# First modulation vectors computed as columns, their weights in two loads, in an adaLN block with attention and channel mix on 8 cores

**Profile.** The page is one execution under the profiler, slowest core; times in us unless marked ns, Lnnn a source line. Parts: engine busy times, 40 slices in busy tenths (PEclk is TensorE's granted clock), DMA queues, the critical chain, the costliest instruction groups (busy, mean ns, idle before and its releaser), DMA issues.

```text
span 137.7 us, 3271 instructions; the slowest of 8 cores (133.3 to 137.7 us)
## 1 busy us (share of the span) xinstructions
PE 128.2 (93%) x1292; PEld 95.7 (70%) x1292; DVE 97.9 (71%) x189; ACT 80.1 (58%) x117; POOL 43.4 (32%) x74
## 2 busy tenths in 40 slices
PE   6889899977999989998999899999999999999991
PEld 2258688856677646765666667768778779888981
DVE  6645818895399999958889967726795463586863
ACT  6953465760229345189735944799899743515540
POOL 5493022663004511041320661399251300002000
PEclk9999999996899999999999999999999999999999
DMA  3997597940536400069106100000000000100014
GB/s 93 197 171 228 205 276 248 363 135 30 204 121 186 164 0 0 12 208 301 33 5 124 38 0 5 6 4 5 0 0 5 0 0 0 76 2 5 5 71 152
DMA packets 9870, 12.66 MB, mean 92 GB/s; under 512 B 888, under 2 KB 7552, under 8 KB 9728
## 3 DMA queue, kind: packets, MB, share of 16 engines
q1 hardware_dynamic: 9712, 12.46, 30.3%
q10 hardware_dynamic: 144, 0.00, 0.1%
HBM read 4.98 MB, written 1.05 MB: 44 GB/s over the span
## 4 chain that ended last, share of the span: by engine, by line
PE 70%; DVE 16%; DMA 8%; issue 2%; ACT 2%; POOL 1%; SPq 0%; DVEq 0%; ACTq 0%
PE ring L587 18%; PE ring L561 13%; PE ring L479 9%; DVE rmax L867 9%; PE ring L541 8%; PE ring L504 7%; PE ring L614 5%; DMA mod_sb<-mod_w 4%; DMA xin<-x 4%; DVE rmax L859 3%; PE ring L570 3%; PE ring L516 2%; PE ring L579 2%; PE ring L604 1%; ACT PT L696 1%
## 5 line engine op out<-in xcount | busy, mean ns | idle before, releaser
L696 ACT ACTIVATE PT<-ring 128x1024 f32<-128x1024 f32 x40 | 38.7, 1034 | 2.8 <-PE ring L541 2.6
L867 DVE TENSOR_REDUCE rmax<-ring 128x2 f32<-128x768 f32 (+1 forms) x32 | 32.6, 1085 | 4.1 <-PE ring L516 3.9
L1039 POOL TENSOR_SCALAR_AFFINE_SELECT PT<-PT 128x512 f32<-128x512 f32 (+1 forms) x24 | 19.0, 803 | 37.8 <-ACT PT L696 37.8
L504 PE MATMUL ring<-Ks,Qs 64*128 64x256 f32 (+3 forms) x128 | 20.8, 376 | 3.0 <-DVE rmax L859 1.6
L561 PE MATMUL ring<-PT,Va 128*32 128x256 f32 (+1 forms) x384 | 19.4, 346 | 0.1
L541 PE MATMUL ring<-Qs,Ks 64*128 64x256 f32 (+1 forms) x192 | 18.6, 304 | 0.5 <-ACT PT L696 0.2
L1046 POOL TENSOR_TENSOR rs<-nw,powers 128x2 f32<-128x2 f32 (+1 forms) x9 | 6.4, 711 | 34.4 <-DVE nw L796 34.4
L479 PE MATMUL ring<-hT,qk_sb 128*128 128x256 f32 x64 | 17.0, 418 | 0.2 <-ACT hT L662 0.2
L561 PEld LDWEIGHTS ring<-PT,Va 128*32 128x32 f32 x384 | 12.0, 109 | 6.4 <-ACT PT L696 1.0
L541 PEld LDWEIGHTS ring<-Qs,Ks 64*128 64x128 f32 x192 | 13.2, 186 | 4.0 <-issue 1.9
L504 PEld LDWEIGHTS ring<-Ks,Qs 64*128 64x128 f32 x128 | 11.0, 185 | 7.2 <-issue 4.3
(11 more groups left out here) (83 smaller groups left out, 185.1 us busy)
## 6 DMA issues: line engine op xcount, KB each, us to landing
Ks<-post_area SPq DMA_DIRECT2D x12, 256.0 KB, 3.0
Qs<-post_area SPq DMA_DIRECT2D x12, 256.0 KB, 2.7
xin<-x SPq DMA_DIRECT2D x4, 256.0 KB, 5.0
gated_w<-mod_w SPq DMA_DIRECT2D x1, 1024.0 KB, 7.6
late_sb<-late_w SPq DMA_DIRECT2D x4, 256.0 KB, 4.7
out<-post_area SPq DMA_DIRECT2D x3, 256.0 KB, 2.1
mod_sb<-mod_w SPq DMA_DIRECT2D x1, 512.0 KB, 5.9
gate_sb<-gate_rows SPq DMA_DIRECT2D x2, 256.0 KB, 4.5
```

The costliest lines, as they stand in the source:

```text
L504: mm(ring[:, banks[par], at:at + w], Qs[b][rows, n, q * P:(q + 1) * P], Ks[b][rows, n, 0:w], start=(at == 0), stop=False, skip_group_check ...
L696: fn(PT[:, k % PT_PAIRS, :, :], pair(("score", s, o, v)), ACT.Exp, scale=SCALE).then_inc(taken["act"], 1)
L867: v.tensor_reduce(out=rmax[:, s, qh, n:H:PAIRS], in_=banks[:, :, 0:(qh + 3) * P], axis=AX.X, op=ALU.max)\
L1039: g_.affine_select(out=part, in_=part, compare_op=ALU.is_ge, fill=0.0, base=0, pattern=[[0, 2], [0, heads], [1, P]], channel_multiplier=-1 ...
```

**Timings so far.**

| | before |
|---|---|
| time, median of 3 runs | 139.05 us (138.73 to 140.05) |
| profiled execution: its own time | 139.46 us |
| its span on the slowest core (3) | 137.7 us |
| spans of cores 0 to 7 | 137.4, 133.7, 136.7, 137.7, 136.5, 136.4, 135.5, 133.3 us |
| mean granted TensorE clock of cores 0 to 7 | 0.987, 0.997, 0.985, 0.988, 0.987, 0.986, 1.0, 1.0 |
| busy on core 3: PE, DVE, ACT, POOL | 128.2, 97.9, 80.1, 43.4 us |

**Reference program.**

```python
mod = (silu(c) @ wmod).reshape(16, 6, 1, 256)
sa, ca, ga, sb, cb, gb = (mod[:, i] for i in range(6))
ga, gb = (sign(g) * max(abs(g), 0.25) for g in (ga, gb))
h = layernorm(x) * (1 + ca) + sa                 # sa, ca: the first modulation vectors
q, k, v = split(h @ in_proj_weight.T)            # 16 heads of 16, 512 tokens
x = x + ga * (softmax(causal(q @ k.T / 4)) @ v @ out_proj_weight.T)
h = layernorm(x) * (1 + cb) + sb
x = x + gb * sigmoid(xr @ W_r.T) * (relu(xk @ W_k.T)**2 @ W_v.T)   # xr, xk: h mixed with the token before
```

**Patch.** The weights of sa and ca are stored so that each half of the features (c = 0, 1) is one load of 256 KB; loads 5 and 4 bring them. Per half, TensorE takes 128 weight columns as the stationary operand and the two columns of silu(c) as the moving one, and VectorE writes 0.5 times the result plus (0, 1) to modc. The step mod0 replaces mod 0 and mod_t 0; xn_t waits per half for its vectors. In the first projection of the kernel the matmuls of half 0 go ahead of those of half 1 and wait for hT's half 0 alone. Loads 1 and 9 wait for the second half of the weights, loads 2 and 3 for load 1. Five warm steps are gone and the fills of Qs and Ks stand at other places.

```diff
 SCHEDULE = """
-...; fill 0 0 2; load 5; stats1 0 0;
-warm 8; load 7; warm 9-12; silu; norm1 0 0; warm 13; mod 0; fill 1 1 0; fill 1 0 1; load 8; warm 14; fill 1 0 0;
-xn_t 0 0; mod_t 0; fill 1 1 2; warm 15-16; fill 0 0 3; warm 17-18; fill 0 0 0; warm 19; load 1; load 9; stats1 0 1;
-warm 20; load 3; norm1 0 1; proj 0 1 0; proj 0 0 0; ...
+...; fill 0 0 2; load 5; load 4;
+stats1 0 0; warm 8; load 7; warm 9-12; silu; norm1 0 0; warm 13; mod0 0; xn_t 0 0; mod0 1; masks; fill 1 1 0;
+fill 1 0 1; load 8; warm 14; fill 1 0 0; fill 1 1 2; warm 15; fill 0 0 3; fill 0 0 0; load 1; load 9; stats1 0 1;
+load 3; norm1 0 1; proj 0 1 0; proj 0 0 0; ...
...
                 elif what in (1, 9):
-                    sp.wait_ge(mod1_loaded, 16)
+                    sp.wait_ge(mod1_loaded[EC - 1], 16)
                 elif what in (2, 3):
-                    sp.wait_ge(qk_loaded[0], 16)
+                    sp.wait_ge(x_loaded[0][1], 16)
...
-                elif what == 5:
-                    sp.dma_start(mod1_sb[:, :, :], mod1_w).then_inc(mod1_loaded, 16)
+                elif what < 6:
+                    c = 5 - what
+                    sp.dma_start(mod1_sb[:, c, :, :, :], mod1_w[:, c, :, :, :]).then_inc(mod1_loaded[c], 16)
...
+            def mod0(c):                                    # TensorE
+                bankt = free_bank(("mod0", c))
+                pe.wait_ge(mod1_loaded[c], 16)
+                pe.wait_ge(silu_ready, 1)
+                for k in range(2):
+                    for e in range(EC):
+                        last = mm(bankt[:, B * k:B * (k + 1)], mod1_sb[:, c, e, k, :], sT[:, e, 0:B],
+                                  start=(e == 0), stop=(e == EC - 1))
+                last.then_inc(filled, 1)
...
             def proj(b, which, j):
                 bankt = free_bank(("proj", b, which, j))
+                pe.wait_ge(qk_loaded[which], 16)
+                if proj_at[("proj", b, which, j)] == 0:
+                    for c in range(EC):
+                        if c == EC - 1:
+                            wait_taken("xn_t", b, j)
+                        else:
+                            pe.wait_ge(first_hidden, 1)
+                        for i in range(SL):
+                            last = mm(...)
+                    last.then_inc(filled, 1)
+                    return
                 wait_taken("xn_t", b, j)
-                pe.wait_ge(qk_loaded[which], 16)
...
             def xn_t(b, j):                                 # ScalarE
-                act.wait_ge(modc_ready, 1)
-                act.wait_ge(taken["dve"], PLAN[("mod_t", 0)][2][1])
                 for c in range(EC):
+                    act.wait_ge(taken["dve"], PLAN[("mod0", c)][2][1])
                     last = fn(hT[b][:, c, ...], bankt[:, c * JQ:(c + 1) * JQ], ACT.Identity,
                               bias=modc[:, b, c:c + 1], scale=modc[:, b, EC + c:EC + c + 1])
+                    if (b, j) == (0, 0) and c == 0:
+                        last.then_inc(first_hidden, 1)
...
+            def mod0(c):                                    # VectorE
+                bankt, took = full_bank("mod0", c)
+                dve.wait_ge(unit_ready, 1)
+                v.scalar_tensor_tensor(out=modc[:, :, c:c + EC + 1:EC], in0=bankt[:, 0:2 * B].rearrange("p (k b) -> p b k", b=B),
+                                       scalar=0.5, in1=unit[:, :].unsqueeze(1).to_broadcast([P, B, 2]),
+                                       op0=ALU.mult, op1=ALU.add).then_inc(took, 1)
```

More of the change, by code:

```diff
@@ L57 @@
 SCHEDULE = """
-warm 0; fill 0 0 1; warm 1-2; fill 1 0 3; load 0; warm 3-5; fill 1 0 2; warm 6-7; fill 0 0 2; load 5; stats1 0 0;
-warm 8; load 7; warm 9-12; silu; norm1 0 0; warm 13; mod 0; fill 1 1 0; fill 1 0 1; load 8; warm 14; fill 1 0 0;
-xn_t 0 0; mod_t 0; fill 1 1 2; warm 15-16; fill 0 0 3; warm 17-18; fill 0 0 0; warm 19; load 1; load 9; stats1 0 1;
-warm 20; load 3; norm1 0 1; proj 0 1 0; proj 0 0 0; xn_t 0 1; stats1 1 0; norm1 1 0; values 0 0; load 2; proj 0 1 1;
-proj 0 0 1; stats1 1 1; stack 0 1 0; stack 0 0 0; values 0 1; load 6; stack 0 0 1; fill 0 1 3; xn_t 1 0; max 0 0;
-norm1 1 1; stack 0 1 1; max 0 1; fill 0 1 0; fill 0 1 2; max 0 2; proj 1 1 0; xn_t 1 1; max 0 3-4; gate; mod 1; max 0 5;
+warm 0; fill 0 0 1; warm 1-2; fill 1 0 3; load 0; warm 3-5; fill 1 0 2; warm 6-7; fill 0 0 2; load 5; load 4;
+stats1 0 0; warm 8; load 7; warm 9-12; silu; norm1 0 0; warm 13; mod0 0; xn_t 0 0; mod0 1; masks; fill 1 1 0;
+fill 1 0 1; load 8; warm 14; fill 1 0 0; fill 1 1 2; warm 15; fill 0 0 3; fill 0 0 0; load 1; load 9; stats1 0 1;
+load 3; norm1 0 1; proj 0 1 0; proj 0 0 0; xn_t 0 1; stats1 1 0; norm1 1 0; values 0 0; load 2; proj 0 1 1; proj 0 0 1;
+stats1 1 1; stack 0 1 0; stack 0 0 0; values 0 1; load 6; stack 0 0 1; fill 0 1 3; xn_t 1 0; max 0 0; norm1 1 1;
+stack 0 1 1; max 0 1; fill 0 1 0; fill 0 1 2; max 0 2; proj 1 1 0; xn_t 1 1; max 0 3-4; gate; mod 1; max 0 5;
 fill 1 1 1; stack 1 1 0; max 0 6-7; max 1 0; fill 1 1 3; proj 1 0 0; max_t 0; max 1 1-3; stack 1 0 0; proj 1 1 1;
-values 1 1; max 1 4; score 0 0 0; fill 0 1 1; max 1 5; score 0 0 1; max 1 6; warm 21; score 0 0 2; mask 0 0; max 1 7;
+values 1 1; max 1 4; score 0 0 0; fill 0 1 1; max 1 5; score 0 0 1; max 1 6; warm 16; score 0 0 2; mask 0 0; max 1 7;
 score 0 1 0; max 1 8-10; load 11; max 1 11; values 1 0; mask 0 1; max 1 12; mask 1 0; score 0 1 1; load 13; max 1 13;
@@ L92, in schedule @@
     return order
-TAKEN_BY = {"mod": "dve", "mod_t": "dve", "gate": "act", "xn_t": "act", "proj": "dve", "values": "act", "max": "dve",
+TAKEN_BY = {"mod0": "dve", "mod": "dve", "mod_t": "dve", "gate": "act", "xn_t": "act", "proj": "dve", "values": "act", "max": "dve",
             "max_t": "dve", "score": "act", "head_t": "dve", "attn_t": "act", "out_proj": "dve", "xn2_t": "act", "key": "act",
@@ L173, in adaln_attention_channel_mix_kernel @@
         gated_w = sb("gated_w", [P, 2, B, EC, E])
-        mod1_sb = sb("mod1_sb", [P, EC, 2 * E])
+        mod1_sb = sb("mod1_sb", [P, EC, EC, 2, P])
         small_sb = sb("small_sb", [P, 2 * EC + EC * B])
@@ L177, in adaln_attention_channel_mix_kernel @@
         modc = sb("modc", [P, B, 8])
-        mod_rows = sb("mod_rows", [P, 2, P])
+        mod_rows = sb("mod_rows", [P, P])
+        unit = sb("unit", [P, 2])
         th_sb = sb("th_sb", [P, EC, B])
@@ L227, in adaln_attention_channel_mix_kernel @@
         x_loaded = [[sem(f"x{b}{j}_loaded") for j in range(2)] for b in range(B)]
-        small_loaded, mod1_loaded, mod2_loaded = sem("small_loaded"), sem("mod1_loaded"), sem("mod2_loaded")
+        small_loaded, mod1_loaded, mod2_loaded = sem("small_loaded"), [sem(f"mod1{c}_loaded") for c in range(EC)], sem("mod2_loaded")
         qk_loaded = [sem("q_loaded"), sem("k_loaded")]
@@ L241, in adaln_attention_channel_mix_kernel @@
         th_ready, silu_ready, modc_ready = sem("th_ready"), sem("silu_ready"), sem("modc_ready")
+        unit_ready, first_hidden = sem("unit_ready"), sem("first_hidden")
         gate_step, gate_ready, gate_stored, gate_loaded = (sem("gate_step"), sem("gate_ready"), sem("gate_stored"),
@@ L427, in warm @@
                 mm(free_bank(("warm", k)), warm_b[:, 0:P], warm_b[:, :], start=True, stop=True)
+            def mod0(c):
[7 more added lines that the diff above has]
+                last.then_inc(filled, 1)
             def mod(part):
                 bankt = free_bank(("mod", part))
-                pe.wait_ge((mod1_loaded, mod2_loaded)[part], 16)
-                pe.wait_ge(silu_ready, 1)
+                pe.wait_ge(mod2_loaded, 16)
                 for c in range(EC):
@@ L436, in mod @@
                         at = part * E + i * P
-                        last = mm(bankt[QUARTER * i:QUARTER * (i + 1), 0:P], sT[:, c, :],
-                                  (mod1_sb, mod2_sb)[part][:, c, at:at + P],
+                        last = mm(bankt[QUARTER * i:QUARTER * (i + 1), 0:P], sT[:, c, :], mod2_sb[:, c, at:at + P],
                                   start=(c == 0), stop=(c == EC - 1))
@@ L444, in mod_t @@
                 bankt = free_bank(("mod_t", part))
-                if part == 0:
-                    pe.wait_ge(ident_ready, 1)
                 wait_taken("mod", part)
-                transpose(bankt[:, 0:P], mod_rows[:, part, :], ident[:, :]).then_inc(filled, 1)
+                transpose(bankt[:, 0:P], mod_rows[:, :], ident[:, :]).then_inc(filled, 1)
             def gate():
@@ L474, in proj @@
                 bankt = free_bank(("proj", b, which, j))
+                pe.wait_ge(qk_loaded[which], 16)
[6 more added lines that the diff above has]
+                        for i in range(SL):
+                            last = mm(bankt[:, i * JQ:(i + 1) * JQ], qk_sb[:, which, c, i * P:(i + 1) * P],
+                                      hT[b][:, c, j * JQ:(j + 1) * JQ], start=(c == 0 and i == 0), stop=(c == EC - 1),
+                                      skip_group_check=True)
+                    last.then_inc(filled, 1)
```

(23 more changed lines are left out.)

**Predicted.** The prediction took a relay of loads in the first 17 us as the bound; the smaller of two savings, 1.25 us, less little, gave 137.7, and a shorter or moved clock dip 137.6 us, 8 times in 10 between 136.0 and 139.5.

**Effect.** Change in run time: +0.97%.

| | before | changed |
|---|---|---|
| time, median of 20 runs each | 138.98 us | 140.22 us |
| ratio, 95% interval | | 1.0097 (1.0066 to 1.0128) |
| profiled execution: its own time | 139.46 us | 141.17 us |
| its span on the slowest core | 137.7 us (core 3) | 139.1 us (core 2) |
| span of a core, mean over many executions | 135.1 us (190 cores' spans, of 24 executions beside the experiments) | 136.2 us (156, of the 20 runs above) |

The changed kernel is slower by 1.0%.

What follows compares the result with a forecast made beforehand.

Steps and rivals of the forecast that it cites:

- The vectors come as columns and the projections start and end 1.7 us earlier: First 17 us: without row copy and transpose, projections start and end some 1.7 us earlier, ending near 12.1 instead of 13.85.
- x's second quarter loads in 3.6 in place of 4.85 us and is transposed 1.25 us earlier: First 17 us: no longer sharing queues with x's last two quarters, its transposes may start near 13.3 instead of 14.54.
- The rest is mostly TensorE's own work and moves ahead whole: Behind the front: all later work starts earlier by the smaller saving, 1.25 us, less little, giving 137.7 us.
- The strongest way to the other side: Near 25 us: delayed x quarters push later loads, eating 1.25 us and adding a 1.7 us dip; about 140.7; slower 0.14.
- a shorter or moved clock dip: Between 30 and 38 us, where a lower granted clock lost 1.7 us: a changed dip makes 137.7 into 137.6 us.

**Why the forecast failed.**

The forecast was 137.6 us, a gain of 1%; the change cost 1% (138.98 to 140.22 us). The main cause: in the new order of steps ScalarE makes four fills of Ks (copies of a constant pattern, 3.9 us together; one stood there before) between scaling the first quarter and copying its first projection. The copy came at 12.58 us although the matmuls had ended at 11.0 (core 2), the rearranging loads that read it were issued 1.0 us later (13.6 in place of 12.6, mean of the cores), and a 1 MB load of later weights behind them 0.6 us later. The DMA engines, at 0.9 of their time and more between 16 and 24 us, never caught up, so the last rearranging load of the second token quarter landed at 30.7 in place of 29.8 us, and the max steps that wait for it, with all behind them, started 0.8 us later (31.0 in place of 30.3 us). These two differences are means of eight cores that scatter, with a standard error of 0.6; what bears them out is that within each kernel a core that issued the 1 MB load 1 us later had the last landing 1.6 us later (40 cores, correlation 0.79), and the time: moving two fills in this way in the kernel before, and nothing else, cost 1.5% (0.8 to 2.2%), 140.61 us against 138.88.

Point by point:

- "The vectors come as columns and the projections start and end 1.7 us earlier." The start is 1.0 us earlier. The end of the matmuls followed, but that end mattered through the copy behind it, and the copy was late. The forecast read TensorE's queue and took no account of the fills' new place in ScalarE's.
- "x's second quarter loads in 3.6 in place of 4.85 us and is transposed 1.25 us earlier." The load took 3.7 us in the mean. But 4.85 us was the slowest core's figure; the mean was 4.3 us, so the transposes came 0.6 us earlier. The term was sized on one core in a transfer that took between 2.7 and 6.0 us over the eight.
- "The rest is mostly TensorE's own work and moves ahead whole." This is the step that failed. TensorE was idle for 1.48 us ahead of 31.68 in the kernel before, and the wait was charged to VectorE; in fact the last rearranging load had landed 0.31 us earlier. The front could win no more than that landing moved, and it moved the other way. The first max step of the first quarter was 0.3 us early (21.6 against 21.9), the first of the second 0.8 us late.
- "The strongest way to the other side: the held-back quarters of x push the later loads, TensorE idles longer, a clock dip follows: 140.7 us." The wait, the dip and nearly the time were right, the source for the most part was not: holding the quarters back in the kernel before gave a ratio of 1.0016 (0.9973 to 1.0058), since they fell into a stretch from 12 to 16 us where the DMA engines had room (share 0.58, then 0.80); the cores' spans were 0.5 us longer there (standard error 0.2), so a part of the loss may be theirs. In the changed kernel the two delays meet: share 0.56 from 8 to 12 us and 0.62 from 12 to 16, where it was 0.84 and 0.58. What undoing the hold alone gives in the changed kernel stays open: its four runs took 152.6 to 154.5 us with most cores at a granted clock of 0.81.
- The forecast also counted on "a shorter or moved clock dip"; dips became more frequent. A core whose clock fell to half for 3.4 us at the wait needed about 1.4 us more from the max step to the end than one that kept it (106.0 against 104.6 us); the forecast had sized a dip at 1.7. The mean clock was under 0.993, which one such dip makes, on 0.24 of the cores before and 0.35 after the change, and the slowest of eight sets the time. The Trainium skill, "TensorE: Matmul & The Clock Gate", section "What's actually happening", says that a gate passes fewer clock pulses by how busy TensorE has been; the trace agrees: on core 2 the granted clock fell from 1.0 to 0.5 (from 2.4 to 1.2 GHz) at 31.24 us, inside TensorE's idle stretch of 3.50 us. The length of that stretch alone doesn't sort the cores: 2.42 us of it left the clock of core 0 up in the changed kernel, and behind 1.10 us it fell on core 0 of the kernel before.
- Outside the span another 0.2 us was lost: the time exceeds the slowest core's span by 2.05 us in the changed kernel and by 1.84 before. All four variants of the changed kernel show 2.00 to 2.06, all three of the kernel before 1.83 to 1.85. The changed program has three more semaphores, other weight tensors and other code; which of these it is was not tried.

That the DMA backlog is the wait was shown by issuing the 1 MB load later in both kernels: the last landing came at 27.0 us in the changed one and 27.2 in the other, no core's clock fell between 24 and 38 us, and they took 136.8 us (one execution) and 136.6 us. Between those two the changed kernel was 0.4 us earlier at the max step (standard error 0.3) and 0.1 us shorter in the spans' mean (0.1), so of the front gain hardly anything reaches the end even then. What stays open is the share of the fills in the changed kernel itself: with three of them ahead of the scaling the loads were issued on time and 26 cores' spans had a mean of 135.3 in place of 136.2 us (standard error 0.3), but the one execution of four whose cores all kept clear of 0.81 took 141.07 us, and two of its cores had a clock dip at 9 to 11 us that the changed kernel's trace doesn't have.

**What to carry to other kernels.**

When a step moves ahead on one engine, look at what the schedule puts behind it on the others: filler work that once used an idle stretch can land between a result and its copy to the DMA. Before counting a gain at the front as a gain at the end, find the next point where everything meets, and ask when its last transfer lands, not what the profile names as releaser: here landing plus 0.3 us gave the start of the step on 14 of 16 cores. And where the slowest of eight cores sets the time, size a transfer by all of them.

**What the runs showed of the hardware.**

- The wait ahead of the second quarter ends in a thin tail. DMA share and GB/s of the changed kernel, core 2, from 28 to 32 us in slices of 0.1 us:

```profile
DMA  9999998977642411011111000000000000000000
GB/s 348 358 338 358 338 389 277 287 236 215 184 133 82 113 41 31 31 31 31 41 41 41 20 20 21 20 31 20 20 20 20 20 0 0 0 21 0 0 0 0
```

  From 29.4 us on the share is that of one or two of the 16 DMA engines (20 to 41 GB/s), until near 31.2 us; the last landing comes at 31.67, and TensorE waits for it until 31.98. The kernel before has the same tail, of some 1.6 us on core 3. The Trainium skill, "DMA: Bandwidth & Descriptors", section "Issuing engines are not separate DMA queues", says that DMAs run on the same 16 engines and interleave there, whichever engine issued them. Here one engine issued all of these loads, and the trace agrees in that they shared the DMA engines: the rearranging loads, issued from 20.2 us on, landed on core 2 from 26.3 us on, behind the 1 MB load (25.9 us). Why one engine falls behind wasn't tried.
- The same 256 KB load of x's second quarter took from 2.7 to 6.0 us over the eight cores of one execution of the kernel before. By itself this doesn't say which core ends last: the core with 6.0 us had a span of 135.5 us, the one with 2.7 us 136.4, and the slowest (137.7) had 4.85.
- The order of one load was worth more than the change: issuing 1 MB behind six rearranging loads in the kernel before, with the two steps that use it behind them too, gave 136.61 us, 1.5% less (0.6 to 2.3%).
